# A transformer layer on one core: queries and keys in two fp32r parts, two heads in the two halves of TensorE's rows

**Profiler page.** The page is one execution under the profiler, slowest core; times in us unless marked ns, Lnnn a source line. Parts: engine busy times, 40 slices in busy tenths (PEclk is TensorE's granted clock), DMA queues, the critical chain, the costliest instruction groups (busy, mean ns, idle before and its releaser), DMA issues.

```text
span 272.2 us, 4741 instructions
## 1 busy us (share of the span) xinstructions
PE 257.7 (95%) x1610; PEld 151.0 (55%) x1610; DVE 188.6 (69%) x637; ACT 142.6 (52%) x253; POOL 50.1 (18%) x40
## 2 busy tenths in 40 slices
PE   3999979979999999999999999999999999999996
PEld 3666746533545444433433432324587777779995
DVE  3068999759998898999899999914575554435111
ACT  2243565664456865666666758697725554334000
POOL 0932420411524400000020079200000000000000
PEclk9999999999999999999999999999999999999999
DMA  6950003599684472081120000000000000000111
GB/s 183 341 192 2 1 0 108 179 349 304 183 269 134 116 198 76 5 262 38 57 104 2 2 1 2 2 2 0 1 2 0 1 2 0 0 0 22 39 47 52
DMA packets 15824, 22.32 MB, mean 82 GB/s; under 512 B 1640, under 2 KB 12872, under 8 KB 15800
## 3 DMA queue, kind: packets, MB, share of 16 engines
q1 hardware_dynamic: 15800, 22.01, 25.9%
HBM read 14.37 MB, written 7.34 MB: 80 GB/s over the span
## 4 chain that ended last, share of the span: by engine, by line
PE 75%; DVE 12%; issue 5%; DMA 3%; ACT 3%; POOL 1%; SPq 0%; DVEq 0%; ACTq 0%; POOLq 0%
PE pair L882 14%; PE pv L792 11%; PE bank L746 11%; PE pair L761 10%; PE bank L928 8%; PE pair L636 3%; DVE junk L1301 3%; PE pv L882 3%; PE pair L767 2%; PE pair L698 2%; DMA k_stack<-spread 2%; PE bank L807 2%; ACT region_a L1080 1%; PE pv L698 1%; PE pair L892 1%
## 5 line engine op out<-in xcount | busy, mean ns | idle before, releaser
L1301 DVE CUSTOM_DVE_ANT_0 junk<-bank,cst 128x512 bf16<-128x512 f32 (+1 forms) x192 | 95.1, 554 | 9.3 <-PE bank L746 9.0
L1080 ACT ACTIVATE region_a<-pair 128x1024 f32<-128x1024 f32 (+3 forms) x96 | 73.4, 810 | 31.3 <-PE pair L767 22.4
L746 PE MATMUL bank<-k_stack,q_stack 96*128 96x512 bf16 (+1 forms) x192 | 50.1, 330 | 1.9 <-DMA k_stack<-spread 1.5
L761 PE MATMUL pair<-q_stack,k_stack 99*128 99x512 bf16 (+3 forms) x192 | 48.9, 327 | 0.7 <-ACT region_a L1080 0.6
L792 PE MATMUL pv<-region_a,vals 128*32 128x512 f32 (+3 forms) x384 | 40.9, 498 | 0.1
L746 PEld LDWEIGHTS bank<-k_stack,q_stack 96*128 96x128 bf16 x192 | 16.6, 96 | 39.4 <-DVE mpart L1301 27.3
L761 PEld LDWEIGHTS pair<-q_stack,k_stack 99*128 99x128 bf16 x192 | 17.9, 98 | 17.0 <-ACT region_a L1080 7.4
L767 PE MATMUL pair<-later_b,ident_b 128*128 128x128 bf16 x128 | 24.9, 219 | 0.0
L928 PE MATMUL bank<-w_down_hi,hidden 128*128 128x256 f32 x128 | 23.0, 282 | 0.0
L1117 ACT ACTIVATE vals<-pair 128x512 f32<-128x512 f32 x16 | 9.6, 598 | 22.3 <-PE pair L892 22.3
L928 PEld LDWEIGHTS bank<-w_down_hi,hidden 128*128 128x128 f32 x128 | 19.8, 189 | 0.0
(11 more groups left out here) (154 smaller groups left out, 406.4 us busy)
## 6 DMA issues: line engine op xcount, KB each, us to landing
spread<-region_c SPq DMA_DIRECT2D x8, 384.0 KB, 4.8
q_stack<-spread SPq DMA_DIRECT2D x8, 384.0 KB, 4.0
k_stack<-spread SPq DMA_DIRECT2D x8, 384.0 KB, 4.6
spread<-region_c SPq DMA_DIRECT2D x8, 256.0 KB, 4.3
x_t<-in_xt SPq DMA_DIRECT2D x2, 512.0 KB, 7.4
region_b<-in_x SPq DMA_DIRECT2D x2, 512.0 KB, 8.8
spread<-region_c SPq DMA_DIRECT2D x8, 128.0 KB, 4.2
region_c<-in_wdown_t SPq DMA_DIRECT2D x2, 512.0 KB, 7.0
```

Source lines behind the costliest of these rows:

```text
L746: nc.tensor.matmul(bank[use % RING][:, 0:keys], q_stack[0:KROWS, c, g, j, i % QT * P:(i % QT + 1) * P], k_stack[0:KROWS, g, k, j, 0:keys], ...
L761: last = nc.tensor.matmul(pair[m % 2][:, e, 0:BANK - q0], k_stack[0:KROWS + MROWS, g, b // QT, j, b % QT * P:(b % QT + 1) * P], q_stack[0: ...
L1080: nc.scalar.activation(probs[:, m % PRING, :, 0:columns], pair[m % 2][:, :, 0:columns], ACT.Exp, scale=HD ** -0.5).then_inc(exp_ready, 1)
L1301: nc.vector.tensor_tensor_reduce(junk[:, use % RING, 0:keys], bank[use % RING][:, 0:keys], cst[:, mask:mask + keys], 1.0, LOWEST, ALU.add, ...
```

**Old kernel.**

| | before |
|---|---|
| median time | 274.82 us |
| the profiled execution: its time, its span | 274.52 us, 272.2 us |
| busy over the span: PE, DVE, ACT, POOL | 257.7, 188.6, 142.6, 50.1 us |
| busy from 85 to 110 us: PE, DVE, ACT | 25.00, 22.35, 16.09 us |
| busy from 110 to 140 us: PE, DVE, ACT | 29.36, 27.75, 19.09 us |
| busy from 140 to 170 us: PE, DVE, ACT | 29.68, 28.46, 20.94 us |
| busy from 170 to 190 us: PE, DVE, ACT | 19.00, 10.45, 15.80 us |
| granted clock of TensorE, in every stretch | 1.00 |

**Reference program.**

```python
def _attention(x, Wq, Wk, Wv, Wo):
    q = (x @ Wq.T).reshape(b, s, H, hd)
    k = (x @ Wk.T).reshape(b, s, H, hd)
    v = (x @ Wv.T).reshape(b, s, H, hd)
    scores = einsum('bqhd,bkhd->bhqk', q, k) / sqrt(HD)
    scores = where(causal, scores, finfo.min)
    out = einsum('bhqk,bkhd->bqhd', softmax(scores), v)
    return out.reshape(b, s, d) @ Wo.T

x = x + spectral_layer(layernorm(x))        # fft of q and kv, unit length, cumsum over tokens, product, ifft, W_o
hidden = layernorm(x)
attn = _attention(rmsnorm(hidden, ln1_w), Wq, Wk, Wv, Wo)
mod = 0.1 * tanh(attn @ A)
h = rmsnorm(hidden, ln2_w)
gate = silu(h @ W_in_base.T + mod * (h @ A) @ B)
x = x + hidden + (gate * (h @ W_up_base.T)) @ W_down.T
```

**Patch.** Queries and keys become two parts of fp32r (4 bytes) in 3 slots of 16 rows: 48 rows of fp32 in place of 96 of bf16. Heads 0 and 1 of a unit lie in partitions 0 to 47, heads 2 and 3 in 64 to 111, and a matmul names its half of the array's rows; the chunks alternate between the halves, and a pair holds one head of each. The maxima have two fp32r parts. The second part is written by the subtraction itself, so ScalarE's cast of it and GpSimd's third part are gone. Stacks (four loads a unit, not two) and rows of maxima (two, not one) are loaded by DMAs that GpSimd issues; the ones under the keys come by DMA too. The casts of the MLP's weights on GpSimd run in another order, around the last store of rows. The model behind the order has new terms for loads and for two matmuls side by side.

```diff
-MROWS = 3
+PARTS = 2
+HALF_ROWS = 64
+SROWS = 3 * HD
+MROWS = 2
...
-    return [(j, i, k, min(BANK, (i + 1) * P - k * BANK))
-            for j in range(G) for i in range(c * tiles, (c + 1) * tiles) for k in range(c + 1)]
+    return [(half * G // 2 + j, i, k, min(BANK, (i + 1) * P - k * BANK))
+            for j in range(G // 2) for i in range(c * tiles, (c + 1) * tiles) for k in range(c + 1) for half in range(2)]
+def rows_of(j, n):
+    return slice(j // 2 * HALF_ROWS, j // 2 * HALF_ROWS + n)
...
+LOAD_NS, SWITCH_NS = 115, 80
...
-            pe = start + 2 * (10 + (BANK - q0) * 0.42) + (120 if diagonal(m // 2) else 0)
+            pe = start + max(2 * LOAD_NS, LOAD_NS + 10 + (BANK - q0) * 0.42)
+            if diagonal(m // 2):
+                pe += SWITCH_NS + 120
...
-        q_base, q_stack = next_base(), sb("q_stack", [P, NC, NG, G, BANK], BF16)
-        k_base, k_stack = next_base(), sb("k_stack", [P, NG, NC, G, BANK], BF16)
+        q_base, q_stack = next_base(), sb("q_stack", [P, NC, NG, G // 2, BANK], F32R)
+        k_base, k_stack = next_base(), sb("k_stack", [P, NG, NC, G // 2, BANK], F32R)
...
                 nc.tensor.matmul(bank[use % RING][:, 0:keys],
-                                 q_stack[0:KROWS, c, g, j, i % QT * P:(i % QT + 1) * P],
-                                 k_stack[0:KROWS, g, k, j, 0:keys],
-                                 start=True, stop=True).then_inc(pe_ring, 1)
+                                 q_stack[rows_of(j, SROWS), c, g, j % 2, i % QT * P:(i % QT + 1) * P],
+                                 k_stack[rows_of(j, SROWS), g, k, j % 2, 0:keys],
+                                 start=True, stop=True, tile_position=(j // 2 * HALF_ROWS, 0)).then_inc(pe_ring, 1)
...
                 for e in range(2):
-                    j = 2 * d + e
+                    rows = rows_of(2 * e, SROWS + MROWS)
                     last = nc.tensor.matmul(pair[m % 2][:, e, 0:BANK - q0],
-                                            k_stack[0:KROWS + MROWS, g, b // QT, j, b % QT * P:(b % QT + 1) * P],
-                                            q_stack[0:KROWS + MROWS, c, g, j, q0:BANK],
-                                            start=True, stop=not diagonal(n))
-                    if diagonal(n):
+                                            k_stack[rows, g, b // QT, d, b % QT * P:(b % QT + 1) * P],
+                                            q_stack[rows, c, g, d, q0:BANK],
+                                            start=True, stop=not diagonal(n), tile_position=(e * HALF_ROWS, 0))
+                if diagonal(n):
+                    for e in range(2):
                         last = nc.tensor.matmul(pair[m % 2][:, e, 0:P], ident_b[:, :], later_b[:, :],
                                                 start=False, stop=True)
...
+            def load_stacks(unit):
+                g, c = UNITS[unit]
+                pool.wait_ge(parts_out[c][g * NI // NG], 16 * 2 * PARTS)
+                for w, stack in enumerate((q_stack, k_stack)):
+                    for half in range(2):
+                        place = stack[rows_of(2 * half, SROWS), c, g, :, :] if w == 0 else \
+                            stack[rows_of(2 * half, SROWS), g, c, :, :]
+                        nc.gpsimd.dma_start(place.rearrange("p h n -> p (h n)"),
+                                     spread[w, c, :, g, :, half * S:(half + 1) * S].rearrange("s d n -> d s n"))\
+                            .then_inc(stacked[unit], 16)
+            def store_rows(un):
+                g, c = UNITS[un]
+                pool.wait_ge(mrows_ready, un + 1)
+                for half in range(2):
+                    start = half * HALF_ROWS + SROWS
+                    nc.gpsimd.dma_start(q_stack[start:start + MROWS, c, g, :, :],
+                                 mrows[half * G:(half + 1) * G, un % 2, :]).then_inc(max_landed[un], 16)
...
-                nc.gpsimd.tensor_tensor(part[w][hf][:, 2, cols], source[:, n % 2, :], part[w][hf][:, 1, cols],
-                                        ALU.subtract).then_inc(part3, 1)
...
+            for un in range(NU - 1):
+                if un == 2:
+                    load_stacks(NG)
+                    load_stacks(NG + 1)
+                store_rows(un)
+                if un == 2:
+                    load_stacks(NG + 2)
+                    load_stacks(NG + 3)
+                if un == 3:
+                    split_b()
+            for p in HIGH_ORDER[:4]:
+                high_half(p)
+            store_rows(NU - 1)
+            for p in HIGH_ORDER[4:]:
+                high_half(p)
...
-                nc.vector.tensor_tensor(rest[:, n % 2, :], PART_BANKS[n % 4], part[w][hf][:, 0, c * BANK:(c + 1) * BANK],
+                nc.vector.tensor_tensor(part[w][hf][:, 1, cols], PART_BANKS[n % 4], part[w][hf][:, 0, cols].bitcast(F32),
                                         ALU.subtract).then_inc(rest1, 1)
...
-                need(done.mark(nc.vector.tensor_copy(mparts[:, p, :, 0, :], full)))
-                need(done.mark(nc.vector.tensor_tensor(mrest[:, :, :], full, mparts[:, p, :, 0, :], ALU.subtract)))
-                need(done.mark(nc.vector.tensor_copy(mparts[:, p, :, 1, :], mrest[:, :, :])))
-                nc.vector.tensor_tensor(mparts[:, p, :, 2, :], mrest[:, :, :], mparts[:, p, :, 1, :], ALU.subtract)\
-                    .then_inc(maxp_ready, 1)
+                by_half = full.rearrange("p t (a b) -> p t a b", a=2)
+                need(done.mark(nc.vector.tensor_copy(mparts[:, p, :, :, 0, :], by_half)))
+                nc.vector.tensor_tensor(mparts[:, p, :, :, 1, :], by_half, mparts[:, p, :, :, 0, :].bitcast(F32),
+                                        ALU.subtract).then_inc(maxp_ready, 1)
```

More of the change, by code:

```diff
@@ L45 @@
 K_PART = (0, 1, 2, 0, 1, 0)
[L46 removed]
+STACK_SLOTS = (((0, 2, 1), (2, 3, 1)), ((0, 3, 2), (1, 2, 1)))
 C_DFT, C_IDFT, C_IDENT, C_TRI, C_ONES, C_LATER, C_BLOCK, C_MASK, C_END = (
@@ L158, in attention_order @@
     use, m, step, tile, project = EARLY_USES, 0, 0, EARLY_TILES, 2 * NI
-    half, cast_at = {PROJECT: 0, VALUES: 0}, None
+    half, cast_at, beside = {PROJECT: 0, VALUES: 0}, None, None
     never = float("inf")
@@ L176, in attention_order @@
             (at_use, RING_USE), (at_pair, PAIR), (at_weigh, WEIGH), (at_project, PROJECT), (at_values, VALUES))))
-        if kind in HALF_NS and at_use - pe < LOOK_AHEAD and pe + HALF_NS[kind] + visible + handoff > dve:
+        lasts = HALF_NS.get(kind, 0)
+        if kind == WEIGH:
+            lasts = 230 + (BANK - STEPS[step][2]) * 1.66
+        if kind == PAIR:
+            lasts = LOAD_NS + (BANK - STEPS[m // 2][2]) * 0.42 + (SWITCH_NS + 120 if diagonal(m // 2) else 0)
+        if kind != RING_USE and at_use - pe < LOOK_AHEAD and pe + lasts + visible + handoff > dve:
             start, kind = max(pe, at_use), RING_USE
@@ L183, in attention_order @@
             cast_at = None
+        side, beside = beside, None
         if kind in HALF_NS:
@@ L198, in attention_order @@
                 keys = CHUNKS[UNITS[u][1]][n][3]
-                pe = start + 30 + keys * 0.42
+                rows = CHUNKS[UNITS[u][1]][n][0] // 2
+                begin = max(at_use, side[1] + LOAD_NS) if side is not None and side[0] != rows else start
+                pe = max(pe, begin + 30 + keys * 0.42)
+                beside = rows, begin
                 dve = max(dve, pe + visible) + 85 + keys * 1.04
@@ L204, in attention_order @@
                 if n == len(CHUNKS[UNITS[u][1]]) - 1:
-                    dve += 900
+                    dve += 600
                     split_done[u] = dve + handoff
@@ L219, in attention_order @@
             _, _, q0 = STEPS[m // 2]
-            pe = start + 2 * (10 + (BANK - q0) * 0.42) + (120 if diagonal(m // 2) else 0)
+            pe = start + max(2 * LOAD_NS, LOAD_NS + 10 + (BANK - q0) * 0.42)
+            if diagonal(m // 2):
+                pe += SWITCH_NS + 120
+            else:
+                beside = 1, start + LOAD_NS
             buffer_free = weighed[(m - PRING) // 2] if m >= PRING else 0
@@ L240 @@
 SPLITS = 8
+HIGH_ORDER = (4, 5, 6, 7, 0, 1, 2, 3)
 FREE_AFTER = (4, 4, 5, 5, 3, 3, 3, 3)
@@ L254 @@
 MLP_LOADS = 6
-STACK_LOADS = 2
+STACK_LOADS = 4
 class Counted:
@@ L365, in seq_preln_kernel @@
         ut_base, u_t = next_base(), sb("u_t", [P, NI, S])
-        part = [[region_c.take(3, S, dt=BF16) for hf in range(NI)] for w in range(2)]
-        rest = sb("rest", [P, 2, BANK])
-        q_base, q_stack = next_base(), sb("q_stack", [P, NC, NG, G, BANK], BF16)
-        k_base, k_stack = next_base(), sb("k_stack", [P, NG, NC, G, BANK], BF16)
+        part_bytes = 4 * PARTS * S
+        part = [[placed(f"part{w}{hf}", [P, PARTS, S], region_c.base, (NI * w + hf) * part_bytes) for hf in range(NI)]
+                for w in range(2)]
+        q_base, q_stack = next_base(), sb("q_stack", [P, NC, NG, G // 2, BANK], F32R)
+        k_base, k_stack = next_base(), sb("k_stack", [P, NG, NC, G // 2, BANK], F32R)
```

(94 more changed lines are left out.)

37 lines of the change are left out of this document (9 added, 28 removed).

**Predicted.** Between about 57 and 169 us VectorE and TensorE were taken to share the bound, each waiting for the other. The sum 4 (of which 3 taken) + 2.5 + 1 - 1, about 5 us, gave 269.5 us, between 262 and 278.

**Effect.** New time over old: 1.0701, so slower.

The kernel with the change takes 294.2 and 294.7 us in two executions and 326.0 and 328.3 us in two more, against 274.9 us before. In the slower two TensorE's granted clock lay at half for about 110 us by its mean (0.832 and 0.822); the ratio, 1.0701 (95% interval 1.0673 to 1.0729), is of the other two, with a mean clock of 0.965 and 0.964. The only profile is of an execution of 326.0 us, so I read sizes only from its stretches at a clock of 1.00, up to 86 us and from 196 us on, and not from its total. The kernel is slower by some 19 us.

A forecast was written before the change was run, and what follows sets the result against it.

The forecast's parts named there:

- The terms of the sum, 3, 2.5, 1 and less 1: Gains of 3 us from the split of maxima, 2.5 from waits, 1 after 169 us, less 1 at the head.
- Of the 9.0 us of waits I count 2 to 3 us as won: From 110 to 140 us, VectorE's waits for TensorE's maxima chunks shrink by 2 to 3 us as paired heads relieve TensorE.
- should take some 0.3 us if the halves really overlap: In TensorE's chain, a full pair's two matmuls, side by side, take some 0.3 us instead of 0.43.
- the change for the diagonal mask: Diagonal pairs change type for the mask, a limit on TensorE's relief from two heads side by side; no size given.
- 4 us on VectorE, most of it on the path: Each of 8 units' splits of maxima loses a cast and a subtraction, 0.5 us; 3 of the 4 us counted.
- the 0.33 us: In a split of maxima on VectorE, the time of the cast that was to go.
- The head wins nothing and may lose 1 us: Ahead of the first stack, removed steps and new loads about cancel; a loss of 1 us is counted.
- The steps that went: At the head, the cast (0.53 us) and GpSimd's subtraction (1.16 us) go, near 3 us with the waits between them.
- What comes: At the head, the first stack's 4.52 us load becomes four loads issued by GpSimd, put at 3 to 4 us.
- After 169 us [...] I count 1 us: After 169 us, ScalarE's exponentials follow close behind, so only 1 us is counted as won.
- Pairs run behind the maxima by more than it costs: Rows of maxima also go by GpSimd's DMAs, but pairs run late enough to hide that cost; no size given.
- The way to the other side that the prediction named: GpSimd's loads and rows land late, fp32r matmuls or loads outweigh overlap, VectorE waits more: about 279 us; slower at 0.24.

**Why the prediction was wrong.**

The forecast was 269.5 us, between 262 and 278, with a chance of 0.71 that the kernel gets faster. It takes 294.2 us, 19 us more than before. (The terms of the sum, 3, 2.5, 1 and less 1, give 5.5 us and so 269.3; nothing hangs on that.)

**The step that failed: "Of the 9.0 us of waits I count 2 to 3 us as won".** The forecast took it that two heads side by side relieve TensorE, and its sum gave the type no price. The main cause of the slowdown is fp32r: a weight load of a score takes 183 to 189 ns, where bf16 takes 96 to 100, and no longer hides behind the matmul ahead: a pair started 0.32 us behind a chunk of 512 keys in fp32r and 0.23 us in bf16. With the very same kernel reading only the upper 16 bits as bf16, the time is 283.4 us for 294.2; over the whole array instead of halves the same exchange gives 289.1 us for 297.4. That is 10.8 us, more than half of the 19. VectorE, which had waited 9.0 us for score chunks, waits 24.9 us over the whole array in fp32r at full clock, and 60.7 us in the profile of the change, a part of it for the half clock. The page before had the price of a load in a row that was passed over, the one of the last product's weights, which are fp32r:

```profile
L746 PEld LDWEIGHTS bank<-k_stack,q_stack 96*128 96x128 bf16 x192 | 16.6, 96 | 39.4 <-DVE mpart L1301 27.3
L761 PEld LDWEIGHTS pair<-q_stack,k_stack 99*128 99x128 bf16 x192 | 17.9, 98 | 17.0 <-ACT region_a L1080 7.4
...
L928 PEld LDWEIGHTS bank<-w_down_hi,hidden 128*128 128x128 f32 x128 | 19.8, 189 | 0.0
```

In the last product each load lies among matmuls of the same kind and waits for nothing (idle before: 0.0). A chunk's load often starts only when VectorE has freed a bank (51 times after the change, 36.4 us in all), and VectorE waits for the matmul behind it.

The Trainium skill, "TensorE: Matmul & The Clock Gate", section "Weight-path perf modes", says that the fast weight load is on for weights of 128 columns whose type is not FP32, and that it gave about a factor of 2. By that rule, read so that fp32r counts with FP32, the trace agrees: 189 ns against 99.

**A full pair "should take some 0.3 us if the halves really overlap", for 0.43: the overlap was right, its worth was not.** The two matmuls of a full pair are busy for 0.60 us before, 0.52 in the change at full clock, and 0.48 read as bf16 in halves, so they do overlap. But read as bf16, the kernel takes 222.4 us from its first maximum to the end with heads in halves and 222.7 us over the whole array; the kernel before takes 214.9. Part of what is won in the pairs is paid where half and whole meet: two fp32 matmuls between two chunks take 1.05 to 1.13 us at full clock in both types with halves, and 0.86 to 0.93 us in both types with scores on the whole array and in the kernel before, so some 0.2 us more each time. The prediction had named the change for the diagonal mask, but put no price on it, and did not name the fp32 matmuls. Another part is the clock: in the bf16 profile in halves four such pairs took 3.9 us more at half clock. So it is not shown that halves would gain nothing at full clock.

The Trainium skill, "TensorEngine Tiling (Array Packing)", section "Key Properties", says that a change of tiling mode drains TensorE. By that rule, the trace agrees: the 0.2 us appears in both types and goes with the halves. A load of fp32 weights that no longer hides, 188 ns in these rows, would look the same; the runs do not tell the two apart.

**"4 us on VectorE, most of it on the path", from the shorter split: the mechanism was right, its place was not.** From its first instruction to the next maximum a split took 0.96 us before and takes 0.54 us in the bf16 reading in halves (both of a unit of the later queries), so about 0.4 us for each of eight units, an estimate of 3.4 us in all. The cast that went took 0.17 us; the 0.33 us were read in the row of the one that stays. And VectorE no longer set the pace, as its waits show.

**"The head wins nothing and may lose 1 us": the sign was right, the size too small.** The steps that went, with their waits, had been put at near 3 us; the store of the parts starts 1.3 us earlier. What comes had been put at 3 to 4 us; the way from the start of the store to the loaded stack takes 11.1 us (48.5 to 59.65) for 7.0 (49.8 to 56.8), 4.2 us more. Of these the load has 1.5 us (6.0 for 4.5), and the store, which the sum did not have, 1.5 us (3.2 for 1.7). The first maximum comes at 60.2 us for 57.3: 2.9 us lost.

**"After 169 us [...] I count 1 us": right, and too small.** From the start of the last maximum to the end the change takes 102.2 us at full clock (324.2 less 222.0) for 104.3 (272.2 less 167.9), 2.1 us won.

**"Pairs run behind the maxima by more than it costs" failed once.** In the bf16 reading in halves the row of the fifth unit lands behind 1 MB of MLP weights that another engine issues 0.3 us ahead of it, and TensorE stands for 2.4 us. Holding the weights back took the wait away; three executions then take 279.9, 280.0 and 283.9 us for 283.4, so a gain is likely and not established.

The way to the other side that the prediction named, late loads by GpSimd and fp32r loads that cost more than the overlap gives, was in the main what happened; at 279 us and 0.24 it was priced too low. Open stays how the last 8 us, which the bf16 reading in halves still loses, divide. A later first maximum is 1.8 us of them (59.1 for 57.3), and at half clock four pieces of its chain are 3.9 us longer. The clock's whole share is not known: the change's own executions of 294.2 and 294.7 us have a mean clock of about 0.965, which is some 20 us at half (an estimate: 0.035 x 292.6 x 2), and no run here had both halves and a full clock. The order that was worked out for matmuls side by side, and the loads by GpSimd, were not undone by themselves, so their shares are open too.

**What to carry to other kernels.**

Before scores go from bf16 to a 4-byte type to save rows, read the load of weights in a row of a matmul that already has that type, and ask whether it stays hidden where matmuls are short and each is awaited. Matmuls on part of the array's rows paid some 0.2 us here behind a chunk when whole-array ones followed; putting them together in runs, or leaving them whole, is worth a trial that these runs did not make. When a DMA that is waited for and a large one that no one waits for hang on the same event, issue them in that order: here that took away a wait of 2.4 us, though not yet a clear part of the time.

**What the runs showed that I had not expected.**

TensorE's clock fell from 1.00 to 0.50 in every profiled kernel with scores in halves, all or some of them, and in one of the two with all scores on the whole array (the bf16 reading: 0.87 from 65 to 75 us, and 0.70 from 125 to 135, with a wait of 2.75 us for a row); the whole-array fp32r kernel kept 1.00 in its profile, with a wait of 2.35 us for a row. In halves and bf16, with the MLP weights held back, it fell from 1.00 to 0.50 around 130 us with TensorE busy for 1.96 and 1.88 of 2 us. In the profile of the change it stayed at 0.50 from 87 to 195 us, while TensorE was busy for nearly all of each stretch:

```profile
100.00:125.00 25.00, 24.93 (x127) 10.43 (x123) 12.43 (x51) 9.86 (x16) 12.73 (x16) 0.50 0.52 108
125.00:150.00 25.00, 25.00 (x124) 10.01 (x120) 14.66 (x53) 8.17 (x13) 0.00 (x0) 0.50 0.00 1
```

Why it falls in one execution for 20 us and in another for 100 the runs do not show.
